# Graph attention layer on one core: one block, with the scores and two heads of the last 12 tiles projected ahead

**Profiler page.** One profiled execution on the slowest core, in us unless ns is written; L12 is line 12 of the kernel. 1 busy time (PEld: TensorE's weight loads), 2 busy tenths in 40 slices (PEclk: granted clock), 3 DMA queues, 4 the chain that ended last, 5 costly groups with the idle time before them and its releaser, 6 DMA issues.

```text
span 2321.7 us, 90412 instructions
## 1 busy us (share of the span) xinstructions
PE 2268.4 (98%) x37253; PEld 2171.3 (94%) x37253; DVE 2211.1 (95%) x2096; ACT 1863.0 (80%) x1831; POOL 1630.4 (70%) x989
## 2 busy tenths in 40 slices
PE   8995999999999999999999999999999999999997
PEld 3445999999999999999999999999999999999997
DVE  5778999999999999999999999999999999999998
ACT  2336889887899987899987899988899988777775
POOL 5664899996676767676766676667676666676664
PEclk9997999999999999999999999999999999999999
DMA  8894555443444442344432344433345442211110
GB/s 282 293 307 160 169 164 165 143 148 119 139 141 156 145 133 85 137 134 164 146 124 94 132 134 162 149 122 100 129 134 163 145 127 83 109 46 64 37 37 36
DMA packets 110981, 316.72 MB, mean 136 GB/s; under 512 B 7888, under 2 KB 45136, under 8 KB 104784
## 3 DMA queue, kind: packets, MB, share of 16 engines
q1 hardware_dynamic: 91536, 278.49, 36.5%
q10 hardware_dynamic: 19392, 37.75, 4.8%
HBM read 278.07 MB, written 38.14 MB: 136 GB/s over the span
## 4 chain that ended last, share of the span: by engine, by line
PE 83%; DVE 4%; issue 2%; ACT 2%; POOL 1%; DMA 0%; DVEq 0%; POOLq 0%; ACTq 0%
PE acc L971 41%; PE acc L973 41%; DVE word L752 3%; ACT word L635 1%; DVE moments L762 1%; ACT res L669 0%; ACT word L637 0%; DMA raw<-adj_t_dram 0%; POOL word L865 0%; ACT mask_bytes_odd L626 0%; POOL vals L877 0%; DVE spread L767 0%; ACT s_ps L620 0%; DVE res L813 0%; ACT sums L657 0%
## 5 line engine op out<-in xcount | busy, mean ns | idle before, releaser
L971 PE MATMUL acc<-vals,word 128*128 x18432 | 2099.2, 220 | 16.7 <-DVE word L752 11.6
L973 PE MATMUL acc<-vals,word 128*128 x18432 | 2099.1, 220 | 0.0
L971 PEld LDWEIGHTS acc<-vals,word 128*128 128x128 bf16 x18432 | 1801.8, 98 | 19.8 <-issue 18.8
L973 PEld LDWEIGHTS acc<-vals,word 128*128 128x128 f16 x18432 | 1806.8, 98 | 0.0
L752 DVE SCALAR_TENSOR_TENSOR word<-s_ps,r_word,mask_bytes_even 128x1024 f32<-128x1024 f32 x848 | 1019.1, 1274 | 22.5 <-PE acc L973 18.9
L752 DVE SCALAR_TENSOR_TENSOR word<-s_ps,r_word,mask_bytes_odd 128x1024 f32<-128x1024 f32 x840 | 1011.1, 1273 | 21.4 <-PE acc L973 19.4
L635 ACT ACTIVATE word<-s_sb,neg_r_word 128x1024 f32<-128x1024 f32 x576 | 659.8, 1145 | 196.7 <-PE acc L973 194.6
L865 POOL TENSOR_TENSOR word<-word,mask_bytes_odd 128x1024 f32<-128x1024 f32 x288 | 581.3, 2019 | 294.2 <-ACT word L637 289.5
L865 POOL TENSOR_TENSOR word<-word,mask_bytes_even 128x1024 f32<-128x1024 f32 x288 | 581.1, 2020 | 223.9 <-ACT word L637 220.0
L637 ACT ACTIVATE word<-word,r_word 128x1024 f32<-128x1024 f32 x576 | 663.0, 1151 | 18.7
L347 PE MATMUL ps_h<-w_t,x_t 128*128 128x512 f32 x384 | 167.0, 597 | 9.1 <-DMA w_t<-w_t_dram 7.6
(11 more groups left out here) (84 smaller groups left out, 531.4 us busy)
## 6 DMA issues: line engine op xcount, KB each, us to landing
raw<-adj_t_dram SPq DMA_DIRECT2D x240, 512.0 KB, 3.8
vals<-values_dram SPq DMA_DIRECT2D x40, 1560.0 KB, 6.5
raw<-adj_t_dram ACTq DMA_DIRECT2D x48, 512.0 KB, 5.8
s_sb<-s_rows_dram SPq DMA_DIRECT2D x48, 512.0 KB, 3.7
values_dram<-vals SPq DMA_DIRECT2D x8, 1560.0 KB, 6.1
x_t<-x_t_dram SPq DMA_DIRECT2D x48, 256.0 KB, 5.8
h_dram<-h ACTq DMA_DIRECT2D x12, 1024.0 KB, 8.0
res<-x_dram SPq DMA_DIRECT2D x6, 2048.0 KB, 9.7
```

Source lines behind the costliest of these rows:

```text
L971: nc.tensor.matmul(out, hi[:, i * P:(i + 1) * P], v, start=first and place == 0, stop=False, skip_group_check=True)
L973: last = nc.tensor.matmul(out, lo[:, i * P:(i + 1) * P], v, start=False, stop=True, skip_group_check=True)
```

**Starting point.**

| what | value |
|---|---|
| median of 3 runs | 2323.76 us (2322.2 to 2323.79) |
| profiled execution | 2323.51 us, span 2321.7 us |
| TensorE busy | 2268.4 us, 98% of the span |
| VectorE busy | 2211.1 us, 95% |
| ScalarE busy | 1863.0 us, 80% |
| GpSimd busy | 1630.4 us, 70% |
| one matmul of a frame (18432 of each kind) | 220 ns, pipelined |
| one VectorE word | 1274 ns |
| projecting matmuls | 384 records, 167.0 us |
| HBM | 278.07 MB read, 38.14 MB written |

**Computes.**

```python
h = (x @ W.T + b).reshape(N, H, DH).transpose(1, 0, 2)
a = jnp.einsum('hnd,hdk->hnk', h, aw)
scores = leaky_relu(a[:, :, 0][:, :, None] + a[:, :, 1][:, None, :], 0.2)
scores = jnp.where(adj > 0, scores, -1e9)
p = jnp.where(adj > 0, softmax(scores, axis=2), 0.0)
out = jnp.einsum('hij,hjd->hid', p, h).transpose(1, 0, 2).reshape(N, H * DH)
x = layernorm(x + out)
```

**Change tried.** The two blocks become one, and the buffers are laid out so that the front's lie beside those that the first frame writes. The first 36 tiles are projected in full. Between them, after every second one from tile 11 on, TensorE projects one of the last 12 tiles onto a narrow matrix of 144 columns: 16 columns of scores (the weights multiplied by the attention vectors, made by GpSimd and VectorE) and the 128 columns of heads 0 and 1. The other 384 columns of the last 12 tiles (wide) are projected after that, while the chain of maxima, exponentials and words runs; six of these tiles are taken by VectorE between the words of the first frame. The x tiles of the last 12 tiles are loaded twice. The bound of heads 2 to 7 is found during the first frame, through HBM. The first frame's row of s is spread by TensorE instead of through HBM. ScalarE's loads of `adj` are held to four per three steps of the projection, the stores of h go to SyncE's queue, and GpSimd scales and splits the first head's values in pieces, as the other heads' were. The frames of VectorE and GpSimd are unrolled over heads. The frame's own arithmetic and the order of its tiles are as before.

```diff
+LATE = 12
+FULL = TILES - LATE
+NARROW_FROM = FULL - 1 - 2 * LATE
+EARLY = 2
+NARROW = 2 * HEADS + EARLY * DH
+XS = 4
+STEPS = TILES + LATE
+PRODUCTS = FULL + KB + 1
+LATE_TAKES = (1, 3, 5, 6, 8, 9)
+BOUND_AT = 36
...
+def full_step(i):
+    return i + max(0, min(LATE, (i - NARROW_FROM + 1) // 2))
+def narrow_step(n):
+    return full_step(NARROW_FROM + 2 * n) + 1
+def wide_step(i):
+    return LATE + i
...
+    mask_end = TILES * CHUNK
+    res_end = mask_end + 4 * CT * F_OUT
...
+        "h_first": sb("h_first", [P, FULL, DH]),
...
+    turned = ctx.enter_context(nc.psum_tensor("turned", [P, 512], f32))
+    ps_h = [s_ps[1][:, k * 512:(k + 1) * 512] for k in range(2)]
+    ps_n = [acc[k][:, 0:NARROW] for k in range(2)]
+    ps_top = acc[2][0:HEADS + 1, 0:P]
+    ps_all = acc[0][:, 0:HEADS + 1]
...
+                    if not follows:
+                        for k in range(2):
+                            sp.wait_ge(h_stored[k], 16 * (TILES // STORE_T // 2))
+                        sp.wait_ge(h_late_stored, 16)
...
+                else:
+                    sp.wait_ge(g_rest_set, 1)
...
+            left = list(range(TILES // STORE_T))
+            for m in range(XS, STEPS):
+                sp.wait_ge(projected, m - XS + 1)
+                load_x(m)
+                if left and last_step_of(left[0]) + XS + 1 <= m:
+                    store_h(left.pop(0))
+                if m == full_step(FULL - 1) + XS + 1:
+                    sp.wait_ge(narrow_out, LATE)
+                    sp.dma_start(t["h"][1, :, FULL:TILES, :], h_late[:, :, 1, :]).then_inc(h_late_stored, 16)
+            sp.wait_ge(rows_out, 1)
+            sp.dma_start(t["s_rows"].rearrange("(a r) j -> r a j", r=P), s_rows[:, :, :]).then_inc(rows_stored, 16)
+            sp.wait_ge(mask0_set, TILES)
+            for k in range(RAW):
+                load_raw(0, 0, k)
+            for k in range(2):
+                sp.wait_ge(h_stored[k], 16 * 3)
+            for q in range(2):
+                load_pieces(0, 0, q)
+            while len(left) > 1:
+                store_h(left.pop(0))
+            sp.wait_ge(dens_placed, 1)
+            sp.wait_ge(rests_split, PIECES + 2)
             sp.sem_inc(vals_loaded, 16)
             store_values(0, 0)
-            for q in range(2):
-                load_pieces(0, 0, q)
-            for k in range(RAW):
-                load_raw(0, 0, k)
+            store_h(left.pop(0))
+            sp.wait_ge(late_maxed, 1)
+            sp.dma_start(t["late"], part_late[:, :]).then_inc(late_stored, 16)
+            sp.wait_ge(late_stored, 16)
+            sp.dma_start(late_row[:, :], t["late"].rearrange("p one -> one p").broadcast_to([P, P])).then_inc(late_loaded, 16)
+            sp.wait_ge(rows_stored, 16)
...
+            def load_raw0(i):
+                if i > RAW:
+                    act.wait_ge(projected, (i - RAW) * 3 // 4 + 1)
+                act.dma_start(raw[:, i % RAW, :], adj_tiles[i, :, 0:CHUNK]).then_inc(raw0_loaded[i % RAW], 16)
...
+                        if not (follows or c):
+                            act.wait_ge(h_out, TILES)
...
+                    if not follows and a == masks_from:
+                        act.wait_ge(projected, STEPS)
...
+            for i in range(TILES):
+                make_mask0(i)
+                if i + RAW < TILES:
+                    act.wait_ge(mask0_set, i + 1)
+                    load_raw0(i + RAW)
+            exponentials()
+            act.wait_ge(den_vals_set, 1)
+            nc.scalar.activation(keep["dens"][:, :, :, 0], den_vals[:, :, :], ACT.Copy).then_inc(den_leads_set, 1)
+            act.wait_ge(den_rests_set, 1)
+            place_dens(0, 0)
+            for p in range(2):
+                lead_piece(-1, 0, p)
...
+            act.wait_ge(s0_spread, 1)
+            nc.scalar.activation(s_sb[:, 0, :], s_ps[0][:, :], ACT.Copy).then_inc(s_placed, 1)
+            act.wait_ge(rows_turned, 1)
+            nc.scalar.activation(s_rows[:, :, :], turned[:, 0:3 * P].rearrange("p (a j) -> p a j", a=3), ACT.Copy
+                                 ).then_inc(rows_out, 1)
+            for p in range(2, PIECES):
+                lead_piece(-1, 0, p)
             act.wait_ge(eps_set, 1)
-            place(0, 0)
+            act.wait_ge(s_placed, 2)
+            act.wait_ge(words_set, 3)
...
+            def take_narrow(n):
+                i = FULL + n
+                dve.wait_ge(projected, narrow_step(n) + 1)
+                nc.vector.tensor_tensor(score[:, i, :], ps_n[n % 2][:, 0:2 * HEADS], ba_row[:, :], ALU.add).then_inc(late_scores, 1)
+                nc.vector.tensor_tensor(h_late[:, n, :, :], ps_n[n % 2][:, 2 * HEADS:NARROW].rearrange("p (h d) -> p h d", h=EARLY),
+                                        bias_row[:, 0:EARLY * DH].rearrange("p (h d) -> p h d", h=EARLY), ALU.add
+                                        ).then_inc(narrow_out, 1)
+                dve.wait_ge(narrow_out, n + 1)
+                nc.vector.tensor_reduce(h_max[:, i, 0:EARLY], h_late[:, n, :, :], AX.X, ALU.max, apply_absolute_value=True
+                                        ).then_inc(h_maxed, 1)
...
+            def sum_tile(i):
+                sum_product(product_of_tile(i), score[:, i, :])
+                n = (i - 1) // 2
+                if i % 2 == 1 and n <= KB:
+                    sum_product(product_of_weights(n), w_n[:, n, 0:2 * HEADS] if n < KB else ba_row[:, :])
...
+            def project():
+                dve.wait_ge(rows_loaded, 32)
+                for i in range(FULL):
+                    take_full(i)
+                    if i:
+                        sum_tile(i - 1)
+                    n = narrow_after(i)
+                    if n is not None:
+                        if n == 0:
+                            dve.wait_ge(products_summed, product_of_weights(KB) + 1)
+                        take_narrow(n)
+                take_wide(FULL)
+                sum_tile(FULL - 1)
+                dve.wait_ge(products_summed, PRODUCTS)
+                dve.wait_ge(late_scores, LATE)
+                dve.wait_ge(h_maxed, TILES)
+                nc.vector.tensor_reduce(part_max[:, 0:HEADS], v_view.rearrange("p t h -> p h t"), AX.X, ALU.max
+                                        ).then_inc(parts_maxed, 1)
+                nc.vector.tensor_reduce(part_max[:, HEADS:HEADS + 1], h_max[:, :, 0:EARLY], AX.XY, ALU.max).then_inc(parts_maxed, 1)
+                take_wide(FULL + 1)
+                dve.wait_ge(parts_turned, 1)
+                nc.vector.tensor_reduce(top[:, :], ps_top, AX.X, ALU.max).then_inc(tops_set, 1)
+                take_wide(FULL + 2)
+                dve.wait_ge(tops_spread, 1)
+                nc.vector.tensor_copy(all_max[:, :], ps_all).then_inc(all_maxed, 1)
+                dve.wait_ge(all_maxed, 1)
+                v_max = all_max[:, 0:HEADS]
+                nc.vector.tensor_tensor(lead[:, 0, :].rearrange("p (c h t) -> p c t h", c=CHUNKS, h=HEADS),
+                                        u_view.rearrange("p (c t) h -> p c t h", c=CHUNKS),
+                                        v_max.unsqueeze(1).unsqueeze(1).broadcast_to([P, CHUNKS, CT, HEADS]), ALU.add
+                                        ).then_inc(leads_set, 1)
+                dve.wait_ge(leads_set, 1)
+                nc.vector.tensor_scalar(arg[:, 0, :], lead[:, 0, :], 0.0, None, ALU.max).then_inc(args_set, 1)
+                nc.vector.tensor_tensor(arg[:, 1, :].rearrange("p (t h) -> p t h", h=HEADS), v_view,
+                                        v_max.unsqueeze(1).broadcast_to([P, TILES, HEADS]), ALU.subtract).then_inc(args_set, 1)
+                set_bound(0, all_max[:, HEADS:HEADS + 1], bounds_set)
+                take_wide(FULL + 3)
+                make_packed(0, s_word[:, :], 1)
+                take_wide(FULL + 4)
+                make_packed(1, r_word[:, :], 3)
+                dve.wait_ge(words_set, 2)
+                nc.vector.tensor_scalar(neg_r_word[:, :], r_word[:, :], -1.0, None, ALU.mult).then_inc(words_set, 1)
+                take_wide(FULL + 5)
+                dve.wait_ge(words_set, 3)
...
+            def end_of_front(made):
+                for i in range(FULL + 6, TILES):
+                    if LATE_TAKES[i - FULL - 6] == made:
+                        take_wide(i)
+                        if i == TILES - 1:
+                            dve.wait_ge(h_maxed, TILES + LATE)
+                            nc.vector.tensor_reduce(part_late[:, :], h_max[:, :, EARLY:HEADS], AX.XY, ALU.max).then_inc(late_maxed, 1)
...
+            def bound_rest():
+                dve.wait_ge(late_loaded, 16)
+                nc.vector.tensor_reduce(part_late[:, :], late_row[:, :], AX.X, ALU.max).then_inc(late_maxed, 1)
+                dve.wait_ge(late_maxed, 2)
+                set_bound(1, part_late[:, :], late_bounds)
+                dve.wait_ge(late_bounds, 3)
```

(206 more changed lines are left out.)

397 lines of the change are left out of this document (119 added, 278 removed).

**After the run.** About level: a run takes 0.33% less time than it did.

Over 17 runs the kernel takes 2315.51 us (2312.38 to 2321.7), the kernel before 2323.65 us (2321.88 to 2324.34): a ratio of 0.9967, 95% interval 0.996 to 0.9975. That is 8.1 us less. The runs also lie further apart than before, 9.3 us instead of 2.5 us. The profiled execution, with 2313.12 us and a span of 2311.3 us, is one of the faster ones; its span is 10.4 us shorter than that of before.

A forecast was written before the change was run, and what follows sets the result against it. The prediction took TensorE to bound the frames, so only their start could move: 2323.8 us, less 16 us for the earlier start, plus 3 us for transfers, about 2311 us, with 2301 to 2318 us as the range.

The forecast's parts named there:

- the change leaves the frames alone and only their start can move: In the frames TensorE is busy for all 41 us; their matmuls stay, and their effective start moves from 206 to about 190 us.
- TensorE never pauses for long, so the clock should stay at 1.00.: From projection into the first frame, some words are ready from near 176 us, so TensorE keeps full clock; saves 16 us.
- TensorE is free for the first frame at about 190 us.: At the end of projection: first phase to about 153 us, then wide tiles, transposes and takes; frames before started in effect at 206 us.
- The narrow tiles: In projection, 8 passes each with weight loads of 190 ns set a floor of 1.5 us; 12 tiles take 18 us.
- 153 us: End of the full and narrow tiles: 124 us for 36 full, 18 us for 12 narrow, 11 us of start and stall.
- the forecast's three terms for them: After the narrow tiles: twelve wide tiles 31 us, eleven transposes about 2 us, takes between VectorE's words some 3 us.
- the wide tiles and VectorE's takes set the start, and the transfers cost 3 us on top: At the frames' start, about 190 us; 49 MB by the arguments need 167 us at 294 GB/s against the chain's 164 us.
- the strongest way to end slower is a front that starves for transfers: In the front, late x tiles and masks at 240 GB/s: frames at about 230 us, time 2348 us; slower by over 0.2%: 0.07.

**Why the prediction was right, and where its terms were off.**

The prediction was 2311 us with 2301 to 2318 us as the range, and 2315.5 us came, 8.1 us faster in place of 12.8 us: direction and range held, the size was about two thirds of the forecast. The main cause of what was measured is that the first frame's chain (maxima, exponentials, words, first values) now runs beside projection, so TensorE begins the frames at 189.5 us in the profile instead of 202.6 us, and at full clock. Against that stands a new stall in the first frame: SyncE's queue stands about 9 us for a 512-byte store to HBM, ScalarE stands 10.8 us for a raw tile behind it, and TensorE loses 5.0 us and then runs at a granted clock of 0.50. That stall is what is missing from the forecast: with the small store and its load taken off that queue the kernel took 2309.85 us, 12.3 us less than the kernel before in the same set of runs (2322.14 us), close to the 12.8 us forecast.

Step by step:

- That the change leaves the frames alone and only their start can move. This is the step that failed. With the frames' matmuls unchanged, the stretch from their first matmul to the end took 2121.8 us, and 2114.5 us once the small store and its load were taken off SyncE's queue. Against the changed kernel's two profiles that is 7.3 and 6.3 us; in the medians the kernel went to 0.9943 of the kernel before, from 0.9967 and 0.9974 in two sets of runs of the changed kernel. Of the 7.3 us of the first profile 5.0 us are the gap. Behind it 75 matmuls start between 215.3 and 222.0 us; at full clock 71 start in 4.0 us (222 to 226 us), so the 75 would take 4.2 us in place of 6.7, an estimate of 2.5 us for the lower clock. The forecast's sum had no term for either, though the exchange with its wait stands in the diff ahead of the loads of the first frame.
- "TensorE never pauses for long, so the clock should stay at 1.00." It held up to 209 us (0.98 from 172 to 190 us). After 5.0 us without work TensorE's granted clock was 0.50 from 214 to 220 us, and 1.00 again from 222 us on, once it had worked. So the clock was lost for the same reason and missed with it. The Trainium skill, page "TensorE: Matmul & The Clock Gate", section "Part 1: The HAM clock gate (the "warmup" mystery)", tells of two levels, and says that idleness lowers the clock and work raises it again; the trace agrees, 0.50 behind the gap and 1.00 before it and later.
- "TensorE is free for the first frame at about 190 us." 189.5 and 192.3 us were measured in the two profiles of the changed kernel. But two terms were off and cancelled, by luck. The narrow tiles (those of 144 columns) were put at 1.5 us each, as if their 8 weight loads of 190 ns ran one after another. Two full tiles and a narrow one took 7.85 us (141.82 to 149.67 us in TensorE's timeline), of which the two full ones were 6.87 us, so a narrow tile is 1.0 us: 96 weight loads of 190 ns, 18.2 us in a row, cover only 13.4 us in the trace, so they overlap. That is 6 us less for all 12, and 3.2 us of it went to waits for x tiles: the phase ended at 149.7 us and not 153 us. The wide tiles with transposes and waits took 39.8 us (149.67 to 189.49 us), where the forecast's three terms for them (31, 2 and 3 us) make 36 us.
- That the wide tiles and VectorE's takes set the start, and the transfers cost 3 us on top. The price was fair, 2.5 and 5.3 us in the two profiles beside the 187.0 us below; the order was not. In all five profiles with every raw tile loaded and wide tiles of full width the frames start 25.8 us after the last mask ends (163.7 to 189.5, 166.4 to 192.3, 164.7 to 190.5, 170.1 to 195.9 and 166.9 to 192.7 us). With the last four raw tiles left out the mask ended at 156.9 us, and the start moved to 187.0 us, right behind 14.8 us of wide tiles without a pause. With the wide tiles cut to 8 columns the frames still started 24.5 us after the last mask (168.3 to 192.8 us). So the transfers of the front are the first limit of the new kernel's start, and the wide tiles come next, at about 187 us.
- That the strongest way to end slower is a front that starves for transfers. It starved a little: the arguments of the exponentials were ready at 160.7 us and the exponentials began at 165.0 us, once the last mask was made. The landing of the last raw tile differs between profiles by 6.4 us (mask ends from 163.7 to 170.1 us) and the start of the frames follows it. It is the likeliest reason for the wider spread of the runs (9.3 us instead of 2.5 us); the run-by-run link was not measured, as only profiled executions show the mask.

One part of the change did little by the trace: the hold on ScalarE's raw loads, at four per three steps. From 25 us on, each load was issued within 0.1 us of the end of the mask that freed its buffer, so the hold didn't act; from 10 to 166 us ScalarE waited 100.9 us for raw tiles that were already in flight (97.3 us from 10 to 176 us in the kernel before). Whether the hold helps in the first 25 us was not tried.

**What to carry to other kernels.**

When a front is overlapped with the stage behind it, the first thing to list is every wait on an in-order queue at the seam, with all that stands behind it. A round trip of a few bytes through HBM costs what its answer takes, and everything issued later pays as well; it belongs on a queue with nothing urgent behind it. And after moving one load out from behind such a wait, look for the next: with the raw loads put ahead of the wait, the load of the s row took their place as the blocker and a gap of 4.4 us stayed.

**What was not expected of the hardware.**

A store of 128 pieces of 4 bytes to HBM held SyncE's queue for 9.4, 9.1, 8.1, 7.9, 9.0 and 8.4 us in six profiles (from its issue to the next one), though 4 us of that, in the first, passed with no traffic at all. Its load back as a row took 2.8 us there, and a 192 KB store of the same queue 3.2 us. In the kernel before, such a 192 KB store, with no other transfer under way, landed in 2.0 us. The long wait needs neither the last 768 KB of h ahead of the small store (7.9 us with it behind) nor the 1560 KB of values still under way (8.1 us where they had landed before it was issued). Whether it comes from the size of the pieces, or from whatever transfers are under way when the store is issued, was not tried, so its cause stays open.

The Trainium skill, page "DMA: Bandwidth & Descriptors", section "Anatomy of one DMA — SWDGE (gpsimd) path", puts the fixed cost of a transfer on GpSimd's path at about 2 us, mostly the receipt of the write, and says it can be a surprisingly long delay where the target is HBM. The load's 2.8 us and the 2.0 us above lie near that, on SyncE's queue; the small store's 7.9 to 9.4 us do not.
